# Ten idle products, wider bias products, an earlier activation table and a new order of work in a transformer layer

## The chip, the cores and the metric

The kernel runs on one core of one Trainium2 chip. The metric is the time of one execution on the device in microseconds (us), of which the median of three is taken. The core has TensorE (PE in the profile; PEld is its loading of weights), VectorE (DVE), ScalarE (ACT), GpSimd (POOL) and SyncE (SP), which issues all DMAs here. Each engine works through its own list of instructions in the order written; they meet only at semaphores.

## What is computed

The input x is 8 sequences of 512 tokens with 256 features (float32). Each is normalised, goes through an attention layer with its own feed-forward part, is added to the input, normalised again and goes through a second feed-forward part with ternary weights:

```python
u  = layernorm(layernorm(x)) * ln1_w + ln1_b
Q  = elu(u @ q_w.T + q_b) + 1; K = elu(u @ k_w.T + k_b) + 1; V = u @ v_w.T + v_b
a  = causal_linear_attention(Q, K, V) @ o_w.T + o_b
x1 = layernorm(x) + a
h  = gelu((layernorm(x1) * ln2_w + ln2_b) @ f1_w.T + f1_b)
y  = x + x1 + h @ f2_w.T + f2_b
g  = gelu(layernorm(y) @ ternary(W_fc).T)
out = y + (layernorm(g) * ln3_w + ln3_b) @ ternary(W_proj).T
```

`ternary(W)` compares W with a threshold that is half the mean of its absolute values. The result must be close to float32.

## The kernel before

One sequence is 4 tiles of 128 tokens; a "half" h is two of them. The weights stay on the core. For float32 accuracy most operands are held as a high part and a low part (`_hi` and `_lo`, rounded by ScalarE and subtracted by VectorE), and a product is three matmuls (`split3`, L207 to L209): hi times hi, lo times hi, hi times lo. Products that need no second part of one operand use two matmuls (`scores` L314 and L315, `fc` L416, `proj` L464). Some early ones are plain float32, which the trace shows as two instructions each.

For a sequence g the steps are these. VectorE takes the statistics of the first norm (`ln1_stats`), GpSimd the reciprocal roots (`ln1_rstd`), ScalarE normalises (`u_norm`), TensorE transposes (`tu`), ScalarE and VectorE split the transposed result (`u_hi`, `u_lo`). `qk_mm` makes Q and K, which `qk_max` (VectorE), `qk_exp` (ScalarE), `qk_sum` (VectorE) and `qk_hi`, `k_dup` and `qk_lo` finish; `scores` and `v_mm` follow; masks and splits (`ae_`, `ad_`, `af_`, `v_hi`, `v_lo`) lead to `attend`, one for each tile. `attn_out` on VectorE divides and adds the residual. The second norm (`ln2_stats`, `ln2_var`, `ln2_rstd`, `ln2_shift`, `z2_norm`) gives z, which `tz2` transposes; `z2_hi` and `z2_lo` split it. `f1(g, m)` for m = 0 to 7 makes a block of 128 hidden features in one of two banks; `gelu` and `h_hi` (ScalarE) and `h_lo` (VectorE) empty it, and `f1(g, m)` waits for `h_lo(g, m - 2)`. `f2(g, m)` sums up the second product; `f2h(7, m, h)` does so for one half alone in the last sequence. Then come the third norm (`y_sum`, `ln3_stats`, `ln3_rstd`, `ln3_shift`, `z3_norm`, `tz3`, `z3_hi`, `z3_lo`), the first ternary product (`fc(g, t, c)`, with `gelu3`), the fourth norm's statistics (`ln4_`), the transposes `tr` with `g_hi` and `g_lo`, the second ternary product `proj(g, h, q)` and `output`.

Before and between the first of these steps stands work on the weights. `wqk_hi`/`wqk_lo`, `wf1_hi`/`wf1_lo` and `wf2_hi`/`wf2_lo` split scaled weights; `wf1_lo` and `wf2_lo` (four parts each, L1247, L1251 and L1150) run on GpSimd. `wvo_mm` and `bvo` join the weights of value and output. `f1b` (L249) folds the second norm's bias into the bias of `f1` by 16 products of one column. `abs_part` (ScalarE, L554) sums the absolute values of the two ternary weights, `theta_sum` and `threshold` make the thresholds, `ternary` (VectorE, L827 and L829, four parts) writes the ternary weights. The raw W_fc lies in the tile `h3` whose half also holds the scaled weights of `wf1_lo`, so SyncE loads it (L191) only after the fourth `wf1_lo`; the raw W_proj (L193) waits for `f1b`.

The order of each engine's list is written out by hand: `first()` holds the weights' work, sequence 0 and the front part of sequence 1; `step(g)`, run for g = 1 to 5, holds the rest of sequence g, the end of g - 1 and the front of g + 1; `last()` ends with sequences 6 and 7. Only the order within an engine's list and the semaphores decide when something runs.

## Time and profile before

| | us |
|---|---|
| median of three executions | 462.28 (462.18 to 462.64) |
| the profiled execution | 463.76 |
| its span, from the first to the last instruction | 462.0 |
| TensorE busy in it | 445.3 |
| VectorE busy | 371.9 |
| ScalarE busy | 321.4 |
| GpSimd busy | 187.0 |
| mean granted clock of TensorE, as a share of full speed | 0.985 |

The profile is of one execution, whose own time stands 1.48 us above the median. Busy times of engines overlap. A row of the timeline gives the start, the time, the engine and line, the operation, and in brackets how long the engine sat idle before it and for whom. The time of a matmul includes its way through the array, which overlaps the next one, so the pace of a stream of matmuls is the distance of their starts.

### The profile page before, as it was taken

The page shows a single profiled execution, that of the slowest core. Times are in us where ns is not written, and L with a number is a line of the kernel's source. Part 1 is how long each engine was busy: PE and PEld are TensorE (multiplying, and loading weights), DVE is VectorE, ACT ScalarE, POOL GpSimd, SP SyncE. Part 2 cuts the span into 40 slices and gives each one's busy share as a digit, 9 for nine tenths or more (in the row PEclk, how much of TensorE's full clock was granted, in tenths as well). Part 3 has the DMA queues.
Part 4 walks back from the last instruction along what each step waited for, and adds up shares of the span by engine and source line. Part 5 has one row for each costly group of instructions (what it writes and reads, how often), then busy time and mean ns, then how long its engine had stood idle before and what let it go on. Part 6 is the DMA issues. An engine that isn't in the chain of part 4 may idle for free.

```text
span 462.0 us, 8924 instructions
## 1 busy us (share of the span) xinstructions
PE 445.3 (96%) x2980; PEld 402.0 (87%) x2980; DVE 371.9 (80%) x1212; ACT 321.4 (70%) x603; POOL 187.0 (40%) x188
## 2 busy tenths in 40 slices
...
GB/s 240 114 98 131 1 2 1 1 23 2 15 54 2 25 0 70 2 23 2 1 69 2 23 2 70 0 25 1 0 70 2 23 1 24 1 24 0 4 21 47
DMA packets 10061, 14.09 MB, mean 30 GB/s; under 512 B 800, under 2 KB 9120, under 8 KB 9504
## 3 DMA queue, kind: packets, MB, share of 16 engines
...
q8 instruction: 24, 0.39, 0.3%
...
## 4 chain that ended last, share of the span: by engine, by line
PE 83%; DVE 8%; issue 5%; POOL 2%; ACT 1%; DMA 1%; POOLq 0%; DVEq 0%; ACTq 0%
PE bank_f L416 13%; PE bank_p L464 11%; PE bank_f L207 6%; PE bank_f L208 6%; PE bank_f L209 6%; PE bank_y L208 6%; PE bank_y L209 6%; PE bank_y L207 6%; PE bank_y L430 5%; PE bank_a L207 4%; PE bank_a L209 4%; PE bank_a L208 4%; PE bank_a L215 3%; PE bank_f L215 2%; PE bank_a L314 1%
## 5 line engine op out<-in xcount | busy, mean ns | idle before, releaser
L1177 POOL TENSOR_TENSOR rs<-ve,neg_half 128x2 f32<-128x2 f32 x48 | 33.7, 702 | 201.3 <-DVE ve L860 199.8
L208 PE MATMUL bank_y<-wf_lo,h_hi 128*128 128x256 f32 x240 | 67.1, 280 | 0.0
L209 PE MATMUL bank_y<-wf_hi,h_lo 128*128 128x256 f32 x240 | 67.1, 280 | 0.0
L207 PE MATMUL bank_y<-wf_hi,h_hi 128*128 128x256 f32 x240 | 67.0, 279 | 0.0
L921 DVE TENSOR_TENSOR h_lo<-bank_f,h_hi 128x512 fp32r<-128x512 f32 x60 | 41.1, 688 | 28.2 <-ACT h_hi L674 28.1
L703 ACT ACTIVATE g_hi<-bank_y,vec 128x256 fp32r<-128x256 f32 x128 | 53.3, 482 | 12.8 <-PE bank_y L430 7.5
L464 PE MATMUL bank_p<-wpj_t,g_hi 128*128 128x256 f32 x240 | 60.9, 290 | 0.0
L1056 DVE SCALAR_TENSOR_TENSOR g_lo<-bank_y,vec,g_hi 128x256 fp32r<-128x256 f32 x128 | 55.3, 478 | 4.6 <-ACT g_hi L703 4.0
L464 PE MATMUL bank_p<-wpj_t,g_lo 128*128 128x256 f32 x240 | 58.3, 280 | 0.0
L666 ACT ACTIVATE bank_f<-bank_f,f_bias 128x512 f32<-128x512 f32 x64 | 42.1, 659 | 22.0 <-PE bank_f L209 21.6
L416 PE MATMUL bank_f<-wfc_t,z3T_hi 128*128 128x512 f32 x128 | 53.9, 421 | 0.7 <-DVE z3T_lo L921 0.7
L694 ACT ACTIVATE h<-bank_f 128x512 f32<-128x512 f32 x64 | 38.5, 602 | 21.6 <-PE bank_f L416 21.4
L207 PE MATMUL bank_f<-z2T_hi,wf_hi 128*128 128x512 f32 x128 | 53.1, 415 | 0.1
L416 PE MATMUL bank_f<-wfc_t,z3T_lo 128*128 128x512 f32 x128 | 51.6, 403 | 0.0
L208 PE MATMUL bank_f<-z2T_lo,wf_hi 128*128 128x512 f32 x128 | 51.2, 400 | 0.0
L209 PE MATMUL bank_f<-z2T_hi,wf_lo 128*128 128x512 f32 x128 | 50.9, 398 | 0.0
L207 PEld LDWEIGHTS bank_y<-wf_hi,h_hi 128*128 128x128 f32 x240 | 45.1, 188 | 1.1
L208 PEld LDWEIGHTS bank_y<-wf_lo,h_hi 128*128 128x128 f32 x240 | 45.1, 188 | 1.0
L464 PEld LDWEIGHTS bank_p<-wpj_t,g_lo 128*128 128x128 f32 x240 | 45.2, 188 | 0.4
L464 PEld LDWEIGHTS bank_p<-wpj_t,g_hi 128*128 128x128 f32 x240 | 45.2, 188 | 0.4
L209 PEld LDWEIGHTS bank_y<-wf_hi,h_lo 128*128 128x128 f32 x240 | 45.1, 188 | 0.0
L1042 DVE BATCH_NORM_STATS2 bn<-h 128x6 f32<-128x512 f32 x64 | 41.2, 682 | 3.3 <-ACT h L694 3.1
...
## 6 DMA issues: line engine op xcount, KB each, us to landing
...
h<-in_f SPq DMA_DIRECT2D x1, 1024.0 KB, 8.0
y_yc<-in_f SPq DMA_DIRECT2D x1, 1024.0 KB, 10.3
h<-in_fc SPq DMA_DIRECT2D x1, 1024.0 KB, 5.0
h<-in_pj SPq DMA_DIRECT2D x1, 1024.0 KB, 4.8
...
```

The source lines that it names most:

```text
L207: pe.matmul(ps, w[0], r[0], start=start, stop=False, skip_group_check=skip)
L208: pe.matmul(ps, w[0], r[1], start=False, stop=False, skip_group_check=skip)
L209: return pe.matmul(ps, w[1], r[0], start=False, stop=stop, skip_group_check=skip)
L416: mm = pe.matmul(bank_f[c][:], z3T[part][:, k, t * P:(t + 1) * P], wfc[:, k, c * 512:(c + 1) * 512], start=(k == 0 and part == 0), stop=(k ...
L464: mm = pe.matmul(bank_p[:, t * D:(t + 1) * D], gr[part][:, (8 * g + 4 * h + q) % RG, i, t * P:(t + 1) * P], wpj[:, m, :], start=(m == 0 an ...
L666: act.activation(bank_f[m % 2][:], bank_f[m % 2][:], ACT.Gelu, bias=f1_bias[:, m:m + 1]).then_inc(s["h_gelu"], 1)
L694: act.activation(h3[:, t, c * 512:(c + 1) * 512], bank_f[c][:], ACT.Gelu).then_inc(s["h3_ready"], 1)
L703: act.activation(gr[0][:, n % RG, i, :], bank_y[q % 2][:, i * D:(i + 1) * D], ACT.Copy, scale=ln3w_c[:, m:m + 1]).then_inc(s["g_hi"], 1)
L921: dve.tensor_tensor(dst, b, hi.bitcast(F32), ALU.subtract).then_inc(s[ready], 1)
L1042: dve.bn_stats(bn[3][:, t, 6 * c:6 * c + 6], h3[:, t, c * 512:(c + 1) * 512]).then_inc(s["ln4_bn"], 1)
L1056: dve.scalar_tensor_tensor(gr[1][:, n % RG, i, :], bank_y[q % 2][:, i * D:(i + 1) * D], ln3w_c[:, m:m + 1], gr[0][:, n % RG, i, :].bitcast ...
L1177: pool.tensor_tensor(rs[n][:, 2 * h:2 * h + 2], ve[n][:, 2 * h:2 * h + 2], neg_half[:, 0:2], ALU.pow).then_inc(s[f"ln{n + 1}_rs"], 1)
```

## The change

Five edits in code, and a new order of all four lists.

- `f1b` multiplies by its bias column repeated 96 times (`2 * BW`, BW = 48) in place of once; the result of block m is read from column 48 m.
- `fill`, a new step on TensorE between `bvo` and `scores(0)`: ten products of 512 columns into a bank that the next writer overwrites.
- `gelu_table`, a new step on ScalarE: a gelu of one column, which loads that function's table.
- In `first()`, VectorE takes `ln1_stats(1, 1)` between `qk_max(0)` and `qk_sum(0)`; ScalarE takes `k_dup(0)` ahead of `wvo_hi`, and `abs_part(0)` ahead of `z2_norm(0, 0)`; TensorE takes the transposes `tu(1, 0)` and `tu(1, 1)` between and behind the last `attend` of sequence 0 and `f1b` behind them; `qk_mm(1)` goes ahead of `f1(0, 0)`. On GpSimd `ln1_rstd(1, 1)` stands ahead of `wf1_lo(1)`, two parts of `wf2_lo` stay behind the second norm's `ln2_rstd(0, 0)` and `ln2_rstd(0, 1)`.
- `step(g)` and `last()` are put in another order; in `step` one `proj` in place of three stands between the value products and `attend(g + 1, 0)`, and in the last sequence the second half's `f2h` come behind all of the first half's, and `tz3(7, 0)` and `tz3(7, 1)` are set apart by two `proj`.

```diff
--- before.py
+++ after.py
...
+BW = 48
...
-        first_exp = sb("first_exp", [P, 1])
+        first_use = sb("first_use", [P, 2])
...
                 pe.wait_ge(s["v_lo"], 1)
                 for m in range(KH):
                     for k in range(KD):
-                        mm = pe.matmul(bank_y[0][:, m:m + 1], f1_raw[:, k, m * P:(m + 1) * P], ln2b_c[:, k:k + 1],
+                        mm = pe.matmul(bank_y[0][:, m * BW:(m + 2) * BW], f1_raw[:, k, m * P:(m + 1) * P],
+                                       ln2b_c[:, k:k + 1].to_broadcast([P, 2 * BW]),
                                        start=(k == 0), stop=(k == KD - 1))
...
+            def fill():
+
+                pe.wait_ge(s["wqk_hi"], KD)
+                pe.wait_ge(s["wf1_hi"], 1)
+                for _ in range(10):
+                    pe.matmul(bank_y[1][:], wqk[0][:, 0, :], wf1[0][:, 0, 0:512], start=True, stop=True)
...
@@ TensorE, first()
+                qkb(); tu(0, 0); tu(0, 1); wvo_mm(); qk_mm(0); bvo(); fill(); scores(0); v_mm(0, 0); v_mm(0, 1)
+                attend(0, 0); attend(0, 1); attend(0, 2); tu(1, 0); attend(0, 3); tu(1, 1); f1b(); tz2(0, 0)
+                tz2(0, 1); qk_mm(1); f1(0, 0); theta_sum(0); f1(0, 1); f1(0, 2); f2(0, 0); f1(0, 3); theta_sum(1)
+                f2(0, 1); f1(0, 4); f2(0, 2); f2(0, 3); f1(0, 5); cpj(); f1(0, 6); spread(); f2(0, 4); scores(1)
                 f1(0, 7); f2(0, 5); f2(0, 6); f2(0, 7); v_mm(1, 0); v_mm(1, 1); attend(1, 0); attend(1, 1)
+                tz3(0, 0); attend(1, 2); attend(1, 3); tz3(0, 1); fc(0, 0, 0); fc(0, 0, 1); fc(0, 1, 0); fc(0, 1, 1)
+                tr(0, 0, 0); fc(0, 2, 0); tr(0, 0, 1); fc(0, 2, 1); tz2(1, 0); fc(0, 3, 0); proj(0, 0, 0)
+                tr(0, 0, 2); tr(0, 0, 3); tz2(1, 1); fc(0, 3, 1); proj(0, 0, 1); tr(0, 1, 0)
@@ TensorE, step(g)
+                f1(g, 0); proj(g - 1, 0, 2); tu(g + 1, 0); f1(g, 1); tr(g - 1, 1, 1); proj(g - 1, 0, 3)
+                tu(g + 1, 1); f1(g, 2); tr(g - 1, 1, 2); tr(g - 1, 1, 3); proj(g - 1, 1, 0); f1(g, 3); qk_mm(g + 1)
+                f1(g, 4); f2(g, 0); f2(g, 1); f2(g, 2); f1(g, 5); f1(g, 6); f2(g, 3); scores(g + 1); f1(g, 7)
+                f2(g, 4); f2(g, 5); f2(g, 6); f2(g, 7); v_mm(g + 1, 0); proj(g - 1, 1, 1); v_mm(g + 1, 1)
+                attend(g + 1, 0); proj(g - 1, 1, 2); proj(g - 1, 1, 3); attend(g + 1, 1); tz3(g, 0)
+                attend(g + 1, 2); tz3(g, 1); attend(g + 1, 3); fc(g, 0, 0); fc(g, 0, 1); fc(g, 1, 0); fc(g, 1, 1)
+                tr(g, 0, 0); tr(g, 0, 1); fc(g, 2, 0); tz2(g + 1, 0); fc(g, 2, 1); fc(g, 3, 0); tr(g, 0, 2)
+                proj(g, 0, 0); tr(g, 0, 3); tz2(g + 1, 1); fc(g, 3, 1); proj(g, 0, 1); tr(g, 1, 0)
@@ TensorE, last(), from the last sequence on
...
+                proj(6, 0, 2); f1(7, 0); f1(7, 1); tr(6, 1, 1); tr(6, 1, 2); proj(6, 0, 3); f1(7, 2); f1(7, 3)
+                f2h(7, 0, 0); f2h(7, 1, 0); f1(7, 4); tr(6, 1, 3); f1(7, 5); f2h(7, 2, 0); f1(7, 6); proj(6, 1, 0)
+                f1(7, 7); f2h(7, 3, 0); f2h(7, 4, 0); f2h(7, 0, 1); f2h(7, 1, 1); f2h(7, 5, 0); f2h(7, 6, 0)
+                f2h(7, 7, 0); f2h(7, 2, 1); f2h(7, 3, 1); f2h(7, 4, 1); f2h(7, 5, 1); f2h(7, 6, 1); f2h(7, 7, 1)
+                proj(6, 1, 1); tz3(7, 0); proj(6, 1, 2); proj(6, 1, 3); tz3(7, 1); fc(7, 0, 0); fc(7, 0, 1)
...
-                act.activation(first_exp[:], neg_half[:, 0:1], ACT.Exp).then_inc(s["tables"], 1)
+                act.activation(first_use[:, 0:1], neg_half[:, 0:1], ACT.Exp).then_inc(s["tables"], 1)
+
+            def gelu_table():
+                act.activation(first_use[:, 1:2], neg_half[:, 0:1], ACT.Gelu).then_inc(s["tables"], 1)
 
...
@@ ScalarE, first()
+                tables(); u_norm(0, 0); u_norm(0, 1); wqk_hi(); ln3_hi(); u_hi(0, 0); u_hi(0, 1); wf1_hi(0)
+                wvo_copy(); wf1_hi(1); wf1_hi(2); qk_exp(0); wf1_hi(3); qk_hi(0); k_dup(0); wvo_hi(); n1(0)
+                ae_hi(0); af_hi(0); v_hi(0, 0); ad_hi(0); v_hi(0, 1); u_norm(1, 0); u_norm(1, 1); wf2_hi(0)
+                u_hi(1, 0); wf2_hi(1); gelu_table(); wf2_hi(2); u_hi(1, 1); abs_part(0); z2_norm(0, 0)
+                z2_norm(0, 1); z2_hi(0, 0); z2_hi(0, 1); abs_part(1); wf2_hi(3); gelu(0, 0); h_hi(0, 0); abs_part(2)
+                gelu(0, 1); h_hi(0, 1); abs_part(3); gelu(0, 2); h_hi(0, 2); gelu(0, 3); h_hi(0, 3); qk_exp(1)
+                gelu(0, 4); h_hi(0, 4); qk_hi(1); rows(); k_dup(1); gelu(0, 5); h_hi(0, 5); n1(1); gelu(0, 6)
+                h_hi(0, 6); gelu(0, 7); h_hi(0, 7); ae_hi(1); af_hi(1); ad_hi(1); v_hi(1, 0); v_hi(1, 1)
+                z3_norm(0, 0); spread_copy(); z3_hi(0, 0); z3_norm(0, 1); z3_hi(0, 1); gelu3(0, 0, 0)
+                gelu3(0, 0, 1); gelu3(0, 1, 0); z2_norm(1, 0); gelu3(0, 1, 1); gelu3(0, 2, 0); g_hi(0, 0, 0)
+                g_hi(0, 0, 1); z2_hi(1, 0); z2_norm(1, 1); gelu3(0, 2, 1); g_hi(0, 0, 2); z2_hi(1, 1)
...
-                dve.tensor_tensor(f1_bias[:], bank_y[0][:, 0:KH], f1b_c, ALU.add).then_inc(s["f1_bias_ready"], 1)
+                dve.tensor_tensor(f1_bias[:], bank_y[0][:, 0:KH * BW:BW], f1b_c, ALU.add).then_inc(s["f1_bias_ready"], 1)
...
@@ VectorE, first()
+                n1_ve(0); u_odd(0, 1); wide_cols(); wqk_lo(); qk_bias_add(); u_lo(0, 0); n1_shift(0); u_lo(0, 1)
+                ln1_stats(1, 0); qk_max(0); ln1_stats(1, 1); qk_sum(0); wvo_add(); qk_lo(0); n1_ve(1); wvo_lo()
+                ln1_shift(1, 0); ae_mask(0); ad_mask(0); af_mask(0); ln1_shift(1, 1); ae_lo(0); af_lo(0); v_lo(0, 0)
+                ad_lo(0); v_lo(0, 1); attn_out(0, 0); attn_out(0, 1); ln2_stats(0, 0); ln2_stats(0, 1)
+                ln2_var(0, 0); u_lo(1, 0); attn_out(0, 2); attn_out(0, 3); ln2_stats(0, 2); ln2_stats(0, 3)
+                ln2_var(0, 1); ln2_shift(0, 0); z2_odd(0, 0); ln2_shift(0, 1); z2_odd(0, 1); u_lo(1, 1)
+                f1_bias_add(); z2_lo(0, 0); z2_lo(0, 1); qk_max(1); ln3_lo(); n1_shift(1); threshold(0); h_lo(0, 0)
+                ternary(0); h_lo(0, 1); ternary(1); h_lo(0, 2); threshold(1); h_lo(0, 3); ternary(2); ternary(3)
+                qk_sum(1); h_lo(0, 4); selectors(); qk_lo(1); h_lo(0, 5); ln1_stats(2, 0); af_mask(1)
+                ln1_stats(2, 1); h_lo(0, 6); ad_mask(1); ae_mask(1); h_lo(0, 7); n1_ve(2); ae_lo(1); ad_lo(1)
+                af_lo(1); y_sum(0, 0); ln3_stats(0, 0); y_sum(0, 1); v_lo(1, 0); ln3_shift(0, 0); v_lo(1, 1)
+                ln3_stats(0, 1); attn_out(1, 0); ln3_shift(0, 1); attn_out(1, 1); ln2_stats(1, 0); z3_lo(0, 0)
+                attn_out(1, 2); z3_lo(0, 1); ln2_stats(1, 1); ln2_stats(1, 2); ln2_var(1, 0); ln1_shift(2, 0)
+                attn_out(1, 3); ln2_shift(1, 0); n1_shift(2); ln2_stats(1, 3); ln2_var(1, 1); ln1_shift(2, 1)
+                ln2_shift(1, 1); g_lo(0, 0, 0); g_lo(0, 0, 1); ln4_stats(0, 0); z2_lo(1, 0); g_lo(0, 0, 2)
+                z2_lo(1, 1); ln4_stats(0, 1); ln4_var(0, 0); ln4_shift(0, 0)
...
@@ VectorE, step(g), around the next sequence's attention
...
+                ln4_shift(g - 1, 1); h_lo(g, 6); ad_mask(g + 1); h_lo(g, 7); ad_lo(g + 1); ae_lo(g + 1); y_sum(g, 0)
+                ln3_stats(g, 0); y_sum(g, 1); v_lo(g + 1, 0); ln3_stats(g, 1); ln3_shift(g, 0); attn_out(g + 1, 0)
+                ln3_shift(g, 1); v_lo(g + 1, 1); output(g - 1, 1); attn_out(g + 1, 1); ln2_stats(g + 1, 0)
+                z3_lo(g, 0); ln2_stats(g + 1, 1); z3_lo(g, 1); ln2_var(g + 1, 0); attn_out(g + 1, 2)
...
@@ VectorE, last(), the end
+                h_lo(7, 6); ln4_stats(6, 3); ln4_var(6, 1); h_lo(7, 7); ln4_shift(6, 1); y_sum(7, 0)
+                ln3_stats(7, 0); ln3_shift(7, 0); z3_odd(7, 0); y_sum(7, 1); ln3_stats(7, 1); z3_lo(7, 0)
+                ln3_shift(7, 1); z3_odd(7, 1); output(6, 1); z3_lo(7, 1); ln4_stats(7, 0); ln4_stats(7, 1)
...
@@ GpSimd, first()
+                consts(); ln1_rstd(0, 0); ln1_rstd(0, 1); n1_rstd(0); wf1_lo(0); ln1_rstd(1, 0); ln1_rstd(1, 1)
+                wf1_lo(1); wf1_lo(2); n1o(0); wf1_lo(3); wf2_lo(0); ln2_rstd(0, 0); wf2_lo(1); ln2_rstd(0, 1)
+                wf2_lo(2); n1_rstd(1); wf2_lo(3); xpb(0); xs(0); ln1_rstd(2, 0); n1o(1); ln3_rstd(0, 0)
+                ln1_rstd(2, 1); ln3_rstd(0, 1); ln2_rstd(1, 0); n1_rstd(2); ln2_rstd(1, 1); y_cpj(0); ln4_rstd(0, 0)
+                correct(0, 0); xpb(1); xs(1)
...
```

## Rows read from the trace of the kernel before

**Rows 1.** Windows, one period: us, us; busy (count) PE, PEld, DVE, ACT, POOL; clock; DMA
```profile
333.51:386.40 52.89, 52.89 (x367) 48.26 (x366) 43.87 (x147) 38.75 (x73) 21.60 (x23) 1.00 0.07 21
```

**Rows 2.** Windows, stretches in which TensorE waits or its clock is low
```profile
16.79:19.34 2.55, 0.00 (x1) 0.01 (x1) 2.29 (x5) 2.45 (x5) 2.47 (x4) 0.99 0.00 0
19.34:22.70 3.36, 3.36 (x12) 3.17 (x13) 2.67 (x12) 2.47 (x5) 3.02 (x3) 0.50 0.00 0
...
33.00:39.80 6.80, 6.62 (x25) 5.69 (x26) 6.01 (x21) 5.09 (x11) 5.68 (x6) 0.50 0.43 155
...
69.90:73.00 3.10, 1.87 (x13) 1.45 (x13) 3.03 (x16) 1.51 (x3) 2.02 (x4) 1.00 0.00 0
...
435.37:439.15 3.78, 2.15 (x14) 1.41 (x13) 3.57 (x8) 2.19 (x4) 1.60 (x2) 1.00 0.08 28
439.15:442.60 3.45, 3.45 (x10) 2.69 (x9) 0.86 (x3) 1.19 (x2) 1.28 (x1) 0.51 0.14 48
```

**Rows 3.** Timeline of TensorE in the front: start, us, what, [idle before]
```profile
13.76 0.39 PE L208 MATMUL bank_p<-uT_lo,wqk_hi 128*128 128x512 f32 x1
13.99 0.40 PE L209 MATMUL bank_p<-uT_hi,wqk_lo 128*128 128x512 f32 x1
...
15.75 1.03 PE L240 MATMUL bank_a<-xa 128*128 128x256 f32 x4
...
29.59 3.73 PE L249 MATMUL bank_y<-vec,h 128*128 128x1 f32 x32
...
42.96 0.51 PE L207 MATMUL bank_f<-z2T_hi,wf_hi 128*128 128x512 f32 x1
```

**Rows 4.** Timeline of VectorE in the front
```profile
15.90 0.70 DVE L939 SCALAR_TENSOR_TENSOR bank_p<-bank_p,qk_relu 128x512 f32<-128x512 f32 x1 [0.73 <-ACT bank_p L611]
...
19.92 0.74 DVE L873 BATCH_NORM_STATS2 bn<-x_odd 128x6 f32<-128x256 f32 x2
...
21.04 0.21 DVE L878 TENSOR_SCALAR ve<-mv 128x1 f32<-128x1 f32 x2
...
39.98 2.19 DVE L829 SCALAR_TENSOR_TENSOR wfc_t<-h,theta,y_yc 128x1024 fp32r<-128x1024 f32 x1
...
45.16 1.28 DVE L829 SCALAR_TENSOR_TENSOR wfc_t<-h,theta,y_yc 128x1024 fp32r<-128x1024 f32 x1
```

**Rows 5.** Timeline of GpSimd in the front
```profile
14.63 1.04 POOL L1247 TENSOR_TENSOR h<-h,vec 128x512 f32<-128x512 f32 x1
...
16.98 0.70 POOL L1164 TENSOR_TENSOR rs<-ve,neg_half 128x2 f32<-128x2 f32 x1
...
20.38 2.52 POOL L1197 TENSOR_TENSOR xa<-xa,rows_b 128x512 f32<-128x512 f32 x2 [0.34 <-ACT xa L571]
```

**Rows 6.** Timeline of SyncE's queue: the load of W_fc is issued
```profile
25.30 0.34 SPq L191 DMA_DIRECT2D h<-in_fc  x1
```

**Rows 7.** The page's part on DMAs: the same load, KB, us to landing
```profile
h<-in_fc SPq DMA_DIRECT2D x1, 1024.0 KB, 5.0
```

**Rows 8.** Timeline of ScalarE in the front
```profile
32.03 1.06 ACT L554 ACTIVATE g_hi<-h 128x1024 fp32r<-128x1024 f32 x1
...
33.09 0.59 ACT L571 ACTIVATE z<-xa,sh,rs 128x256 f32<-128x256 f32 x1
...
39.59 1.28 ACT L666 ACT_TABLE_LOAD   x1
40.89 0.66 ACT L666 ACTIVATE bank_f<-bank_f,f_bias 128x512 f32<-128x512 f32 x1
```

**Rows 9.** Timeline of VectorE, sequence 1: from the last f2 to the value split
```profile
67.28 0.69 DVE L1022 TENSOR_TENSOR y_yc<-bank_y,y_yc 128x512 f32<-128x512 f32 x1 [0.37 <-PE bank_y L209]
...
69.87 0.68 DVE L921 TENSOR_TENSOR v_lo<-bank_a,v_hi 128x512 fp32r<-128x512 f32 x1
```

**Rows 10.** The chain that ended last: three `proj` in a row in one period
```profile
121.91 2.80 PE bank_p L464 x24
```

**Rows 11.** Timeline of TensorE: one `tz3` of the last sequence
```profile
435.94 0.65 PE L215 MATMUL bank_f<-ident,z 128*128 128x128 f32 x4 [0.29 <-ACT z L571]
```

More of the change, by code:

```diff
@@ L470, in first @@
             def first():
-                qkb(); tu(0, 0); tu(0, 1); wvo_mm(); qk_mm(0); bvo(); scores(0); v_mm(0, 0); v_mm(0, 1)
-                attend(0, 0); attend(0, 1); attend(0, 2); attend(0, 3); f1b(); theta_sum(0); tz2(0, 0); tz2(0, 1)
-                tu(1, 0); tu(1, 1); f1(0, 0); f1(0, 1); qk_mm(1); f1(0, 2); f1(0, 3); f2(0, 0); theta_sum(1)
-                f2(0, 1); f2(0, 2); f1(0, 4); f2(0, 3); f1(0, 5); cpj(); f1(0, 6); spread(); scores(1); f2(0, 4)
+                qkb(); tu(0, 0); tu(0, 1); wvo_mm(); qk_mm(0); bvo(); fill(); scores(0); v_mm(0, 0); v_mm(0, 1)
```

170 lines of the change are left out of this document (57 added, 113 removed).

## The prediction

> **What bounds the kernel now.** I read the busy shares first, then windows over the span, then TensorE's timeline where a window showed idle time or a low clock. In the five periods from 121.91 to 386.40 us TensorE is busy for all of each period, 52.9 us [rows 1]; the last stands there, all five are alike. A new order cannot shorten them, since it holds the same products; it can only lengthen them. What can be won lies in the front and in the tail, and is of two kinds.
>
> The first is the clock. The granted clock is 0.50, the 1.2 GHz level, from 19.34 to 22.70, after 2.55 us in which TensorE had no product; from 33.00 to 39.80, after the bias products, which issue without a gap but with one column each; and from 439.15 to 442.60, after 3.78 us of which 2.15 were busy [rows 2, 3]. At the 2.4 GHz level the same work would take half as long, so the ceilings are 3.36/2 = 1.7, 6.62/2 = 3.3 and 3.45/2 = 1.7 us, 6.7 in all. The second is waiting: 3.78 - 2.15 = 1.6 us at the last third norm, 3.10 - 1.87 = 1.2 us at sequence 1's attention [rows 2]. The 7.1 us before the first product, ahead of all changed work, stay.
>
> **The ten products.** One product of 512 columns follows another in 13.99 - 13.76 = 0.23 us [rows 3], so ten take 2.3 us, or 4.6 at the low level. They fit the hole. `bvo` can start behind `qk_mm` at 13.99 + 0.23 = 14.2, since ScalarE now copies its operand ahead of two weight splits; of its eight instructions four take 1.03 [rows 3], so it ends at about 16.2. The products fill 16.2 to 18.5. Their direct price is nothing while `scores(0)` starts later than that; without this cover it is 2.3 us.
>
> `scores(0)` does start later, even later than before. `ln1_stats(1, 1)` takes 21.04 + 0.21 - 19.92 = 1.3 us [rows 4] and now stands between `qk_max` and `qk_sum`. `qk_max` starts as before, when `qk_mm` ends (TensorE runs without a gap up to there, so what moves on VectorE and ScalarE ahead of it changes nothing), and leaves VectorE at 15.90 - 0.73 = 15.2; the statistics run to 16.4. So `qk_sum` starts at 16.4 in place of 15.9 [rows 4], and the chain behind it, and the scores, come 0.5 us later: 19.8 in place of 19.3. Does the clock hold over 18.5 to 19.8? It stayed at 1.00 through 69.90 to 73.00, a stretch with 1.2 us idle, and fell behind 435.37 to 439.15 with 1.6 [rows 2]. The hole here is 1.3 us, nearer to the first; I take that it holds. Then scores and values give back 1.7 us, and `attend(0, 0)` starts some 1.7 us earlier.
>
> **What the second norm makes of that.** Nothing of it is left when z is transposed, by a new wait. On GpSimd `ln1_rstd(1, 1)` now stands ahead of `wf1_lo(1)`. Its input is ready at 16.5, but GpSimd is free of `wf1_lo(0)` at 14.63 and of `ln1_rstd(1, 0)` 0.70 later [rows 5], at 15.3, so it idles 1.2 us with all weight splits queued behind. From 17.2 come two `wf1_lo` at 16.98 - 14.63 = 2.35 us, `n1o(0)` at 2.5, and the fourth `wf1_lo` [rows 5]: 17.2 + 4.7 + 2.5 + 2.35 = 26.7. SyncE issues the load of W_fc behind that one, at 26.7 in place of 25.3 [rows 6]; it lands 5.0 us later [rows 7], at 31.8. ScalarE has `abs_part(0)`, which reads it, in front of `z2_norm(0, 0)`. It takes 33.09 - 32.03 = 1.1 us and its readout 0.2 [rows 8], so z2 starts at 33.0, just as before [rows 8], though the norm itself is ready at about 31.7. Two `wf2_lo` behind the norm's roots cost nothing: `f2` needs the last part past 41, and it is done by 38.4. SyncE's next load, W_proj, waits for `f1b` and comes no later than before.
>
> `f1b`, now behind the transposes of sequence 1, lies in 29.0 to 32.6, and TensorE waits 1.0 us for z. Wider products show nowhere in this trace. One column costs 3.73/32 = 0.12 us per instruction; 256 columns cost 1.03/4 = 0.26 with the last one's way out [rows 3], so `f1b` takes 3.7 to 8.2 us; below 3.7 is out, since it loads the same weights as often. I take 3.7: four transposes of 128 columns in 0.65 us, way out and all [rows 11], are no slower, and 96 columns are fewer. At 8.2 the start of `f1` would move from 36.2 to about 39.
>
> **From z to the end of the front.** z2's first half is ready 0.6 us after 33.0 [rows 8]: `tz2` at 33.65 and, for the second, 34.15, each 0.65 [rows 11]; then ScalarE with 0.6 and VectorE with 0.7 [rows 8, 9]: `f1(0, 0)` starts at 36.2, with `qk_mm(1)`, six products of 0.23, done in the gap. `f1(0, 0)` takes 1.4 us, the way out, gelu (0.66 [rows 8]), rounding (0.6) and subtraction (0.7) 2.2 with their hand-overs: `f1(0, 2)` starts at 39.9, where it started at 42.96 [rows 3]. That is 3.1 us, from full clock, from two transposes moved ahead, and from the gelu table, whose load (1.28 us [rows 8]) now lies ahead of ScalarE's wait for W_fc; without that wait it would put 1.5 us with its one-column gelu in front of z2. Then `h_lo(0, 1)` stands behind `ternary(0)`. Beside GpSimd's work that took 2.19 us in place of 1.28 [rows 4], and does so again, as `xpb` and `xs` run from 38.4: `f1(0, 3)` waits 0.7 us, of which 0.5 is loss. The later ternary parts run uncontended, as `n1o(1)` moves behind them. At sequence 1's attention an earlier `v_lo(1, 1)` saves about 0.2 of the 1.2 us. Front: 3.1 - 0.5 + 0.2 = 2.8 us.
>
> ScalarE's table, row against rule. The gelu follows its load at once: 39.59 + 1.28 = 40.87, start 40.89 [rows 8]. The Trainium skill (ScalarE: Activation LUTs, What ACT_TABLE_LOAD costs) adds about 1.38 us of draining to each switch. By that `abs_part(0)` would start 0.7 us later and the forecast would rise by as much; the trace does not agree, and I leave it out.
>
> **The tail.** Before, both halves' products end together, and three `proj` (2.80 us [rows 10]) are all that covers two chains of sum, statistics, root, shift, norm. A chain is 0.7 for the sum, 1.3 for the statistics, 0.7 for the root, 0.3 for the shift and 0.6 for the norm [rows 4, 5, 8, 9], with hand-overs 3.9 us. Now the first half's products end 4.2 us earlier (six `f2h` of six products at 2.80/24 = 0.117 [rows 10]), which hides its chain. The second half's is covered by one `proj`, one transpose and two `proj`, 3.3 us, so `tz3(7, 1)` waits about 0.7, and `fc(7, 0, 1)` some 0.5 for `z3_lo(7, 1)`, with `output(6, 1)` ahead of it on VectorE. Idle time falls from 1.6 (some 2.0 if counted from the start of the last product's way out) to 1.2, as in the stretch at 69.90 where the clock stayed. So 0.7 of waiting and 1.7 of clock: 2.4 us.
>
> **The sum.** 2.8 + 2.4 = 5.2 us off; against the profiled execution, 463.76 - 5.2 = 458.6 (span 456.8); the same saving from the median of 462.28 gives 457.1 us.
>
> **Rivals.** (1) The clock falls in the front all the same, behind the ten or the wide products: no row shows wide fp32 products in a row at full clock, and no row a hole between 1.2 and 1.6 us. Low from 33 on as before, it costs `qk_mm(1)` 1.4 and the first `f1` another 0.6: 459.1. For it: the clock stayed low from 33.00 while TensorE was busy for 6.62 of 6.80 us [rows 2]. The Trainium skill (TensorE: Matmul & The Clock Gate, What's actually happening) says that the monitor's window runs freely and does not restart with the kernel; by that a hole of this size could cost the clock in one execution and not in another, which a single trace cannot show. It also names idling as what lowers the clock; here it fell behind bias products issued without a gap [rows 2, 3].
> (2) The clock falls in the tail only: 457.1 + 1.7 = 458.8.
> (3) The change does not do what it says: the clock falls at all three places, and order alone counts: in the front two `tu` of 0.44 moved into earlier work less the 0.5 by which the scores come later, 0.4, and 0.7 in the tail: 462.28 - 1.1 = 461.2.
> (4) Slower: the period gains a wait. In `step` one `proj` in place of three stands between the value products and `attend(g + 1, 0)`, so the cover shrinks by 2.80 x 2/3 = 1.9 us [rows 10]. VectorE needs 69.87 + 0.68 - 67.28 = 3.3 us from `y_sum` to the end of `v_lo` [rows 9], plus 0.2 for the hand-over; TensorE has 12 + 8 + 12 products of 0.117 [rows 10], 3.7 us. The margin is 0.2 us. Were these VectorE steps stretched as the ternary one was (2.19/1.28), the wait would be 3.5 x 0.7 - 0.2 = 2.2 us in each of six sequences: 457.1 + 13 = 470; it passes the old time from 0.9 us a sequence on. Against it: GpSimd runs only the root there.
>
> **How the numbers follow.** Chances: forecast 0.52 (455.6 to 458.4), (1) 0.20, (2) 0.12, (3) 0.09, (4) 0.07. The range 455.0 to 460.2 takes in the forecast, (1) and (2), and leaves out (4), most of (3) and the ends. A measurement of this kernel can tell about 0.2% (0.9 us) from no change. Faster, below 461.4: the forecast, (1), (2) and a third of (3), which at 461.2 lies on the edge, 0.87; within 0.2%: the rest of (3), 0.06; slower: (4), 0.07.
>
> **What would show it.** Right: clock 1.00 from 12.5 on, ten products between 16 and 19, `scores(0)` at 19.8, W_fc issued at 26.7, ScalarE waiting for it, `f1(0, 2)` at 39.9, periods of 52.9, no low clock near the end. Wrong: a clock of 0.50 anywhere behind 13 us before the last product, an `f1b` over 5 us, W_fc landing before 31, a period over 53.2.

## The result and the profile after

| | before | changed | ratio (95% interval) |
|---|---|---|---|
| median, us | 462.25 (461.75 to 462.64, 6 executions) | 459.67 (459.25 to 460.45, 6) | 0.9935 (0.9922 to 0.9948) |
| the same again, in a later session | 463.40 (461.84 to 464.06, 9) | 459.88 (459.01 to 460.34, 5) | 0.9920 (0.9908 to 0.9933) |
| profiled execution, us | 463.76, span 462.0 | 459.38, span 457.6 | |
| mean granted clock in it | 0.985 | 1.000 | |

The change saves 2.6 us by the first pair of medians and 3.5 by the second, where 5.2 were forecast, and 4.4 us between the two profiled executions. First the windows of the changed kernel, which answer to [rows 1, 2]; columns as there. From above: a period, the ten products, the hole behind them, the scores and values, `f1b`, the first `f1`, the third norm's wait in the tail and what follows it.

```profile
232.67:285.49 52.82, 52.82 (x366) 48.31 (x365) 43.77 (x148) 38.94 (x73) 21.29 (x21) 1.00 0.06 21
15.29:17.94 2.65, 2.65 (x12) 1.85 (x10) 2.23 (x9) 2.07 (x4) 1.69 (x3) 1.00 0.02 6
17.94:19.55 1.61, 0.00 (x1) 0.00 (x1) 1.40 (x3) 1.53 (x4) 1.53 (x3) 1.00 0.00 0
19.55:23.00 3.45, 3.45 (x26) 3.37 (x27) 3.24 (x14) 3.07 (x7) 3.37 (x4) 1.00 0.00 0
28.91:32.62 3.71, 3.71 (x34) 3.55 (x32) 3.37 (x17) 3.41 (x7) 2.44 (x4) 1.00 0.47 199
33.00:39.80 6.80, 6.08 (x29) 4.40 (x29) 6.36 (x17) 5.37 (x10) 4.49 (x5) 1.00 0.44 155
...
431.26:434.90 3.64, 2.88 (x26) 2.68 (x25) 3.34 (x13) 1.20 (x2) 0.93 (x2) 1.00 0.00 0
434.90:438.30 3.40, 2.92 (x14) 2.08 (x13) 1.48 (x3) 1.70 (x3) 0.00 (x0) 1.00 0.21 77
```

The clock column reads 1.00 in every line; the three stretches at 0.50 of [rows 2] are gone. TensorE's timeline shows where the products of [rows 3, 11] lie now: the ten products, the scores, `f1b`, the second `tz2`, `f1(0, 0)`, `f1(0, 2)`, `f1(0, 3)`, then `tz3(7, 1)` and `fc(7, 0, 1)` of the tail.

```profile
15.29 2.65 PE L313 MATMUL bank_y<-wf_hi,wqk_hi 128*128 128x512 f32 x10
...
19.55 0.50 PE L323 MATMUL bank_f<-q_stack,k_stack 128*128 128x512 f32 x1 [1.61 <-DVE k_lo L933]
...
28.91 3.71 PE L250 MATMUL bank_y<-vec,h 128*128 128x96 f32 x32
...
33.89 0.63 PE L216 MATMUL bank_f<-ident,z 128*128 128x128 f32 x4 [0.20 <-DVE z L914]
...
35.93 0.50 PE L208 MATMUL bank_f<-z2T_hi,wf_hi 128*128 128x512 f32 x1
...
39.70 0.50 PE L208 MATMUL bank_f<-z2T_hi,wf_hi 128*128 128x512 f32 x1 [0.48 <-DVE h_lo L933]
...
44.19 0.50 PE L208 MATMUL bank_f<-z2T_hi,wf_hi 128*128 128x512 f32 x1 [1.42 <-DVE h_lo L933]
...
434.49 0.66 PE L216 MATMUL bank_f<-ident,z 128*128 128x128 f32 x4 [0.76 <-ACT z L583]
...
436.56 0.50 PE L425 MATMUL bank_f<-wfc_t,z3T_hi 128*128 128x512 f32 x1 [0.48 <-DVE z3T_lo L933]
```

What stands behind the two waits in the front: VectorE from the first `h_lo` through `ternary(0)` (L839 and L841) to the second (compare [rows 4]), then GpSimd's `ln1_rstd(1, 1)`, and ScalarE's table load, `abs_part(0)` and z2 (compare [rows 5, 8]).

```profile
38.96 0.68 DVE L933 TENSOR_TENSOR h_lo<-bank_f,h_hi 128x512 fp32r<-128x512 f32 x1
39.56 1.74 DVE L839 TENSOR_SCALAR y_yc<-h,theta 128x1024 f32<-128x1024 f32 x1
41.33 2.20 DVE L841 SCALAR_TENSOR_TENSOR wfc_t<-h,theta,y_yc 128x1024 fp32r<-128x1024 f32 x1
43.46 0.68 DVE L933 TENSOR_TENSOR h_lo<-bank_f,h_hi 128x512 fp32r<-128x512 f32 x1
```

```profile
16.28 0.70 POOL L1175 TENSOR_TENSOR rs<-ve,neg_half 128x2 f32<-128x2 f32 x1 [0.96 <-DVE ve L890]
```

```profile
28.45 1.28 ACT L532 ACT_TABLE_LOAD   x1
...
31.34 1.06 ACT L566 ACTIVATE g_hi<-h 128x1024 fp32r<-128x1024 f32 x1 [0.29 <-DMA h<-in_fc]
...
32.39 1.08 ACT L583 ACTIVATE z<-xa,sh,rs 128x256 f32<-128x256 f32 x2
```

To see where the time went, take the starts of `fc(1, 0, 0)` and `fc(5, 0, 0)` in each trace and the end of the span. The second trace of the kernel before is from the first experiment, the second one of the changed kernel from `e_after`.

| us | before, [rows 1 to 11] | before, again | changed | changed, again |
|---|---|---|---|---|
| start to `fc(1, 0, 0)` | 129.03 | 129.53 | 126.95 | 127.93 |
| four periods | 211.61 | 211.55 | 211.35 | 211.29 |
| `fc(5, 0, 0)` to the end | 121.41 | 119.92 | 119.34 | 119.36 |
| span | 462.05 | 461.00 | 457.64 | 458.58 |

So the front gave 2.1 us in the first pair and 1.6 in the second, the four periods 0.26, and the end 2.1 or 0.6. The 1.5 us between these last two is the tail's low clock, which the second trace of the kernel before does not have. Part of the front's figure is there before any changed product: `qk_mm(0)`, up to which TensorE's list is the same in both kernels, begins at 12.63 and 12.92 in the two traces of the kernel before and at 12.17 and 12.64 in the two of the changed one. Counted from there the front gave 1.6 and 1.3 us.

### The profile page after: what moved, and what is told of

It is laid out like the page before. It is cut to its first block, busy times and chain, and to the rows that moved or that the text cites. A ratio compares the mean times of both kernels' runs of the same rounds, so it can differ in the third digit from the quotient of the medians.

```text
span 457.6 us, 8944 instructions
## 1 busy us (share of the span) xinstructions
PE 441.3 (96%) x2990; PEld 399.6 (87%) x2990; DVE 372.4 (81%) x1212; ACT 323.0 (71%) x604; POOL 187.1 (41%) x188
## 4 chain that ended last, share of the span: by engine, by line
PE 83%; issue 5%; DVE 4%; POOL 2%; DMA 2%; ACT 1%; SPq 1%; POOLq 0%; ACTq 0%
PE bank_f L425 13%; PE bank_p L473 11%; PE bank_y L208 6%; PE bank_y L209 6%; PE bank_y L439 6%; PE bank_y L210 6%; PE bank_f L208 5%; PE bank_f L209 5%; PE bank_f L210 5%; PE bank_a L208 4%; PE bank_a L210 4%; PE bank_a L209 4%; PE bank_a L216 2%; DMA x_odd<-in_x 2%; PE bank_f L216 2%
## 5 line engine op out<-in xcount | busy, mean ns | idle before, releaser
L706 ACT ACTIVATE h<-bank_f 128x512 f32<-128x512 f32 x64 | 37.7, 598 | 20.3 <-PE bank_f L425 19.8
```

The lines of the kernel that those rows point to most:

```text
L706: act.activation(h3[:, t, c * 512:(c + 1) * 512], bank_f[c][:], ACT.Gelu).then_inc(s["h3_ready"], 1)
```

## The experiments

Ratios compare with the kernel before in the same session; "full" counts the executions with a mean granted clock of 0.999 or 1.000.

| kernel | ratio (95%) | full | median span of these / of the others, us |
|---|---|---|---|
| `e_before`: before, unchanged | 1.0002 (0.9990 to 1.0013) | 0 of 11 | - / 461.2 |
| `e_wide`: before, wide bias products | 0.9975 (0.9961 to 0.9989) | 5 of 12 | 458.6 / 460.7 |
| `e_fill`: before, ten products | 0.9998 (0.9988 to 1.0008) | 0 of 12 | - / 460.7 |
| `e_both`: before, both | 0.9955 (0.9942 to 0.9968) | 4 of 5 | 459.0 / 460.9 |
| `e_nofill`: changed, no ten products | 0.9978 (0.9968 to 0.9989) | 0 of 12 | - / 460.0 |
| `e_narrow`: changed, one column | 0.9960 (0.9945 to 0.9974) | 0 of 7 | - / 459.1 |
| `e_notable`: changed, no early gelu | 0.9932 (0.9917 to 0.9947) | 6 of 6 | 457.9 / - |
| `e_oldlast`: changed, old last() | 0.9951 (0.9934 to 0.9968) | 6 of 7 | 458.4 / 460.3 |
| `e_after`: changed, unchanged | 0.9920 (0.9908 to 0.9933) | 5 of 5 | 458.2 / - |
| `e_abs`: changed, abs_part(0) behind z2 | 0.9941 (0.9928 to 0.9955) | 5 of 5 | 458.9 / - |
| `e_hlo`: changed, h_lo(0, 1) first | 0.9923 (0.9910 to 0.9936) | 4 of 5 | 457.8 / 459.1 |
| `e_best`: changed, four moves | 1.0064 (1.0050 to 1.0077) | 0 of 5 | - / 464.9 |

**The same kernel, eleven times more.** No edit.

> The kernel before, unchanged, to see what its executions have in common. Theory A (fixed loss, the forecast's): the three stretches at low clock cost the same 6.7 us in every execution, so every execution shows a mean granted clock of 0.985, as the profiled one did (462.0 x 0.015 = 6.9 us lost), and the 1.48 us between the profiled execution and the median have nothing to do with the clock. Theory B (loose loss): the same list of instructions loses a different amount to the clock in each execution; a median execution (462.25, span about 460.5) then has a clock of 0.988, and span - (1 - clock) x span is the same for all, 455.1 us (462.0 - 6.9).

Theory A falls. Over all 68 timed executions of the kernel before in these sessions the mean clock is 0.985 in 8 (median span 461.8), 0.988 or 0.989 in 37 (461.3), 0.992 or 0.993 in 22 (460.8) and 0.995 in one (460.0). The profile that the prediction read is of the slowest kind. Theory B holds only in its first half: the clock's loss is loose, but span and clock do not trade one for one, since 0.993 against 0.985 should be 3.7 us and is 1.0. Some of the low stretches are covered. The tail shows the looseness best. The window of the third norm's wait and the one behind it, here, in `e_fill` and in `e_oldlast`, all with the old order there (compare the last two rows of [rows 2]):

```profile
435.85:439.60 3.75, 2.13 (x14) 1.38 (x13) 3.54 (x8) 2.17 (x4) 1.57 (x2) 1.00 0.08 27
439.60:443.05 3.45, 3.45 (x16) 2.48 (x15) 1.91 (x6) 1.79 (x3) 1.29 (x1) 1.00 0.14 49
```

```profile
434.75:438.43 3.68, 2.06 (x13) 1.36 (x12) 3.46 (x8) 2.18 (x4) 1.58 (x2) 1.00 0.06 20
438.43:441.84 3.41, 3.41 (x9) 2.64 (x9) 0.88 (x2) 1.09 (x2) 1.29 (x1) 0.50 0.16 57
```

```profile
433.19:436.94 3.75, 2.12 (x14) 1.38 (x13) 3.54 (x8) 2.16 (x4) 1.57 (x2) 1.00 0.08 28
436.94:440.40 3.46, 3.46 (x17) 2.48 (x16) 1.92 (x6) 1.80 (x3) 1.29 (x1) 1.00 0.14 48
```

Busy and idle time agree within a few hundredths, yet the clock falls behind the wait in [rows 2] and in `e_fill`, and stays in the other two. The Trainium skill (TensorE: Matmul & The Clock Gate, What's actually happening) says that the activity monitor's window runs freely and does not start anew with the kernel; these rows agree with it, but do not show that it is the reason.

**Each code edit in the old order.**

```diff
 e_wide: before, with the changed f1b (96 columns) and f1_bias_add
 e_fill: before, with
-  bvo(); scores(0)
+  bvo(); fill(); scores(0)
 e_both: both of these
```

> The kernel before with the wider bias products alone (96 columns in place of one), in the old order. If the number of columns decides whether the clock holds behind them: no low clock from 33 to 40 us, f1b still about 3.7 us, and a gain between 2.0 us (qk_mm(1) 1.4 and the first f1 0.6, what the forecast's first rival put on that stretch) and 3.3 us (half of 6.62 us busy): 459.0 to 460.3. If the clock falls there for another reason (the hole behind the products, or what came before): no gain, 462.2. If wider products cost their columns (0.26 us each in place of 0.112, 8.2 us): slower, 464 or more.

> The kernel before with the ten idle products alone, in the old order. Forecast: the clock stays at 1.00 from 19 to 23 us, scores(0) and the value products give back 1.7 us, but nothing of it is left at z2, which waits for the load of W_fc behind GpSimd's weight splits, so 462.2 (within 0.4). Rival: the 1.7 us pass through to the end, 460.5. Rival: the products end too early or too late for the hole, the clock falls all the same and the scores start up to 2.3 us later: 462.2 to 464.5.

> The kernel before with both code edits (wide bias products and ten idle products) in the old order: what the clock alone is worth, without a new order. By the forecast: the tail's low clock stays (1.7), the front gains what the wide products gain, 2.0 to 3.3, and nothing for the idle ones: 459.0 to 460.3, so that the new order is worth 2.4 us in the tail and little in the front. Rival: the order is worth nothing or less, then this comes out at or below the changed kernel's 459.67.

The wide products hold the clock behind them and take no longer than the narrow ones (3.71 us), but in the order before this does not bring `f1(0, 2)` forward. The window behind them in `e_wide`; then TensorE, `f1(0, 0)` and `f1(0, 2)`; then VectorE with `ternary(0)` and the first `h_lo`:

```profile
33.60:40.40 6.80, 5.51 (x31) 4.43 (x32) 6.45 (x22) 5.42 (x9) 5.68 (x6) 1.00 0.43 155
```

```profile
37.44 0.50 PE L208 MATMUL bank_f<-z2T_hi,wf_hi 128*128 128x512 f32 x1 [0.54 <-DVE z2T_lo L923]
...
43.21 0.51 PE L208 MATMUL bank_f<-z2T_hi,wf_hi 128*128 128x512 f32 x1 [1.30 <-DVE h_lo L923]
```

```profile
38.98 1.35 DVE L829 TENSOR_SCALAR y_yc<-h,theta 128x1024 f32<-128x1024 f32 x1
40.36 2.20 DVE L831 SCALAR_TENSOR_TENSOR wfc_t<-h,theta,y_yc 128x1024 fp32r<-128x1024 f32 x1
42.48 0.68 DVE L923 TENSOR_TENSOR h_lo<-bank_f,h_hi 128x512 fp32r<-128x512 f32 x1
```

`f1(0, 2)` starts at 43.21 at full clock and started at 42.96 at half [rows 3]: VectorE is busy with `ternary(0)` until 42.48, and ScalarE loads the gelu table (39.41 to 40.69), whatever TensorE's clock is. What the wide products do bring there, 0.9975, comes from the executions that keep the clock everywhere, 5 of 12, which are 2.1 us shorter. The ten products alone bring nothing (0.9998), as forecast for them; both together bring 0.9955, more than the two apart. That fits low stretches that hide a part of each other's price, though with 5 of 12 and 4 of 5 executions at full clock a part of it can be chance.

The median spans side by side say the same. In the kernel before they fall by 0.5 us with each step of the mean clock, from 461.8 (0.985) to 461.3 (0.988 or 0.989) to 460.8 (0.992 or 0.993). In `e_wide` they are 460.7 where something is still low and 458.6 where nothing is: the last low stretch is worth 2.1 us. Why it is worth more than 1.7, half of the 3.41 us that it lasts in the trace of `e_wide`, is not shown. And with the clock held everywhere the old order needs 458.6 (`e_wide`) or 459.0 (`e_both`), the changed kernel 458.1 over its 11 executions: most of what the change saves is that no execution loses the clock.

In the trace of `e_both` the clock stays at 1.00 over the first hole (0.93 us) and is low from 33.99 to 37.40, behind a wait of 1.48 us for the sums of W_fc; wide products alone do not always keep it.

**Each code edit taken out of the new order.** The same edits the other way round.

> The changed kernel without the ten idle products. Theory A (forecast): the clock falls at the hole ahead of scores(0), as at 19.34 before, in every execution; the scores and value products lose 1.7 us, but z2 waits for W_fc anyway (its abs_part ends at 32.39, the norm is ready at 31.7), so 0.7 is hidden and 1.0 passes: ratio to the kernel before 0.9957, about 460.6. Theory B (the clock is lost by chance): executions of two kinds, mean clock 1.000 with the time of the changed kernel and 0.996 or less with 1.0 to 2.1 us more (2.1 is the distance of the two kinds in the kernel before with wide products). Rival: the products only fill idle time, nothing changes, 0.9935.

> The changed kernel with the bias products one column wide, as before. The clock should fall behind them in every execution, as it did in two traces of the kernel before (32.96 to 39.79 and 33.59 to 40.42). Theory A (forecast): that stretch is exposed, and f1(0, 0), f1(0, 1) and qk_mm(1) lose 2.0 to 3.3 us: ratio 0.998 to 1.001. Theory C: it was not the clock that held f1(0, 2) back; in the old order f1(0, 2) starts at 43.2 at full clock (wide products) and at 43.0 at half clock, since VectorE has ternary(0) in front of h_lo(0, 0) and ScalarE the table load. In the new order those two are out of the way, so the low clock should now be exposed here: same 2.0 to 3.3 in this kernel, though nothing in the old order. If it is hidden here too, 0.9935.

Without the ten products the clock was low in every execution, and the price is 0.0043 to 0.0058 in ratio, 2.0 to 2.7 us, or 1.9 by the median spans (460.0 against 458.1 over all 11): more than theory A's 1.0, and not the two kinds of theory B. Windows of the hole and of what follows it, then z2's first half on ScalarE:

```profile
16.05:19.71 3.66, 0.00 (x1) 0.00 (x0) 3.07 (x10) 2.99 (x6) 3.18 (x4) 0.94 0.00 0
19.71:26.06 6.35, 6.35 (x26) 6.16 (x27) 3.83 (x15) 3.79 (x8) 6.19 (x6) 0.50 0.00 0
```

```profile
34.95 0.59 ACT L583 ACTIVATE z<-xa,sh,rs 128x256 f32<-128x256 f32 x1
```

The clock is low for the whole way from the scores to the attention, and z2 starts at 34.95 in place of 32.39 (33.39 in the trace of `e_after`). With one-column products the clock was low in all 7 executions, in the trace from 31.18 to 38.01; `f1(0, 2)` starts at 41.17, and `f1(0, 0)` at 37.08 in place of 35.93. That trace was ahead by then (`scores(0)` at 19.12, not 19.55): counted from `scores(0)`, `f1(0, 0)` comes 1.6 us and `f1(0, 2)` 1.9 us later than in the changed kernel.

```profile
31.18:38.01 6.83, 6.83 (x26) 6.06 (x26) 4.68 (x12) 4.76 (x9) 3.98 (x4) 0.50 0.43 155
```

```profile
41.17 0.50 PE L208 MATMUL bank_f<-z2T_hi,wf_hi 128*128 128x512 f32 x1 [0.49 <-DVE h_lo L932]
```

In the new order this low clock is exposed: 0.0025 to 0.0040, 1.2 to 1.9 us, or 1.0 by the median spans, under both theories' 2.0 to 3.3. The order on top of both edits is worth 0.9955 less 0.9935 or 0.9920, 0.9 to 1.6 us, and 0.9 by the median spans of the executions at full clock (459.0 against 458.1).

**The early gelu.**

```diff
-  wf2_hi(1); gelu_table(); wf2_hi(2)
+  wf2_hi(1); wf2_hi(2)
```

> The changed kernel without the early gelu, so that its table is loaded in front of gelu(0, 0), as before. Forecast: the load's 1.28 us then stands on ScalarE between f1(0, 0)'s end (37.5) and h_lo(0, 0), and ScalarE had 0.92 us idle there, but only because it waited for f1(0, 0) itself; the load is issued with the gelu, behind the same wait, so all 1.28 us pass to f1(0, 2) and, through ternary(0), to f1(0, 3): ratio 0.9963, about 460.9. Rival: the load is taken while ScalarE waits for f1(0, 0), 0.92 us of it are hidden: 0.9943. Rival: fully covered by VectorE's ternary(0): 0.9935.

0.9932: worth nothing. The expectation had the load behind the gelu's wait; ScalarE runs it ahead of that wait. The load on ScalarE, then `f1(0, 2)` and `f1(0, 3)`:

```profile
36.30 1.28 ACT L678 ACT_TABLE_LOAD   x1
```

```profile
39.66 0.50 PE L208 MATMUL bank_f<-z2T_hi,wf_hi 128*128 128x512 f32 x1 [0.87 <-DVE h_lo L933]
...
43.76 0.50 PE L208 MATMUL bank_f<-z2T_hi,wf_hi 128*128 128x512 f32 x1 [1.03 <-DVE h_lo L933]
```

The load begins at 36.30, while `f1(0, 0)`, begun at 35.51, still runs. It adds 0.39 us to the first wait (0.87 against 0.48) and takes it from the second (1.03 against 1.42), so at `f1(0, 3)` nothing is left.

**The tail.** The functions `last()` of all five engines are those of before.

> The changed kernel with the last two sequences in the old order on all five engines. Theory A (forecast): the tail gives up its 2.4 us in every execution, 0.7 of waiting and 1.7 of clock: ratio 0.9987, about 462.0. Theory B: the clock is lost there only in some executions (in three traces in the old order the wait at the last third norm is the same, yet two of them stay at 1.00 behind it): executions at mean clock 1.000 with 0.4 us more than the changed kernel (idle time and hand-overs of the tail 2.77 us against 2.37), and others at 0.996 with 1.9 us more; the median between 460.0 and 461.5.

Theory B: 6 of 7 executions keep the clock, with 458.4 us, 0.3 more than the changed kernel's 458.1; the one at 0.996 has 460.3. By the ratios, low execution included, the old tail costs 0.0016 to 0.0031, 0.7 to 1.4 us. The forecast's 2.4 us in every execution is not there.

**The changed kernel again, and the wait for W_fc.**

```diff
-  u_hi(1, 1); abs_part(0); z2_norm(0, 0); z2_norm(0, 1); z2_hi(0, 0); z2_hi(0, 1); abs_part(1)
+  u_hi(1, 1); z2_norm(0, 0); z2_norm(0, 1); z2_hi(0, 0); z2_hi(0, 1); abs_part(0); abs_part(1)
```

> The changed kernel again, for its spread and as the base of the three below. If the ten products and the wide products hold the clock in every execution: mean clock 1.000 or 0.999 in all, spans of 457.5 to 458.7, ratio 0.9935. If they hold it only mostly: single executions at 0.996, about 2 us longer (as 460.7 against 458.6 in the kernel before with wide products).

> The changed kernel with abs_part(0), which waits for W_fc, moved behind z2's four steps on ScalarE. Forecast: W_fc is what z2 waits for, its first half could start at 31.8 in place of 32.4 and all that follows 0.6 us earlier: ratio 0.9922. Rival: z2's second half is bound by VectorE and GpSimd (its root ends at 32.36, its shift at 32.72, z2_odd(0, 1) at 33.74, and TensorE waits for that one at 33.89), and the removed wait is worth 0 to 0.1 us: 0.9935. The new wait of the forecast would then be there, but cost nothing.

All 11 executions of the changed kernel have a mean clock of 0.999 or 1.000, with spans of 457.3 to 458.7. Without the wait for W_fc nothing is gained; the kernel is rather slower, by 0.0021 or 1.0 us against `e_after` (the intervals overlap by a little), by 0.8 in the median span against all 11. VectorE's `z2_odd` and TensorE's second `tz2`, `f1(0, 3)` and `f1(0, 4)`:

```profile
33.14 0.98 DVE L914 TENSOR_SCALAR z<-xa,rs,sh 128x256 f32<-128x256 f32 x1
```

```profile
34.26 0.63 PE L216 MATMUL bank_f<-ident,z 128*128 128x128 f32 x4 [0.67 <-DVE z L914]
...
44.54 0.51 PE L208 MATMUL bank_f<-z2T_hi,wf_hi 128*128 128x512 f32 x1 [1.20 <-DVE h_lo L933]
...
48.45 0.50 PE L208 MATMUL bank_f<-z2T_hi,wf_hi 128*128 128x512 f32 x1 [0.60 <-DVE h_lo L933]
```

The second `tz2` waits for VectorE, not for ScalarE, as it did in the changed kernel (0.20 at 33.89). The load was not the last thing that z2 waited for: counted from `scores(0)`, `f1(0, 0)` starts after 16.35 us here and after 16.38 in the changed kernel. The price comes later and by way of three engines. ScalarE reaches the last weight split, `wf2_hi(3)`, only behind both sums (37.71 in place of 36.09); GpSimd waits 3.42 us for it in place of 2.18, and its additions `xpb(0)` and `xs(0)` end at 46.70 in place of 44.67; so the second half of `ternary(1)` on VectorE now lies beside them. `xs(0)` and that half, here and then in the changed kernel:

```profile
42.76 3.94 POOL L1229 TENSOR_TENSOR y_yc<-y_yc,xa 128x512 f32<-128x512 f32 x2
45.60 2.19 DVE L841 SCALAR_TENSOR_TENSOR wfc_t<-h,theta,y_yc 128x1024 fp32r<-128x1024 f32 x1
```

```profile
40.71 3.96 POOL L1229 TENSOR_TENSOR y_yc<-y_yc,xa 128x512 f32<-128x512 f32 x2
45.25 1.28 DVE L841 SCALAR_TENSOR_TENSOR wfc_t<-h,theta,y_yc 128x1024 fp32r<-128x1024 f32 x1
```

Counted from `scores(0)`, `f1(0, 3)` is no later than in the changed kernel (24.59 and 24.64), `f1(0, 4)`, which had not waited there, is 0.7 us later, and `fc(1, 0, 0)` 0.8 (`scores(0)` at 19.95 and 19.55, `fc(1, 0, 0)` at 128.19 and 126.95): that is the whole price.

**The wait at f1(0, 3).**

```diff
 e_hlo, VectorE
-  h_lo(0, 0); ternary(0); h_lo(0, 1); ternary(1); h_lo(0, 2)
+  h_lo(0, 0); h_lo(0, 1); ternary(0); ternary(1); h_lo(0, 2)
 e_best: also VectorE  ternary(2); h_lo(0, 4); ternary(3)
   TensorE  f1(0, 5); f1(0, 6); cpj(); f2(0, 4); spread()
   GpSimd   xpb(0); ln1_rstd(2, 0); xs(0); n1o(1)
```

> The changed kernel with h_lo(0, 1) in front of ternary(0) on VectorE. The wait of 1.42 us at f1(0, 3) goes. Theory D: it passes to the end, ratio 0.9904. Rival: VectorE's list is the bound there; it now idles about 1.5 us for h_hi(0, 1) ahead of the ternary weights, which end later, and cpj, which started 0.6 us after the last of them, and f1(0, 6), which started 0.3 us after h_lo(0, 4), take the 1.4 us back: 0.993 to 0.994.

> The same, with three more moves that take the load off VectorE's list: GpSimd's xs(0) behind ln1_rstd(2, 0), so that the ternary parts run beside no more than xpb(0) (their stretch was 1.9 us in the changed kernel: 1.74 and 2.20 in place of 0.76 and 1.28), h_lo(0, 4) ahead of ternary(3), and cpj behind f1(0, 6). If VectorE's list is the bound behind f1(0, 3), 1.0 to 1.4 us pass to the end: ratio 0.9905 to 0.9914, about 458.4 where the changed kernel has 459.6. If something else is: 0.9935.

In `e_hlo` the wait at `f1(0, 3)` is gone and stands at `f1(0, 4)`, with 1.81 us, behind the two ternary parts; the ratio is that of `e_after`. VectorE's list is the bound, as the rival said, though it shows at `f1(0, 4)`, earlier than `cpj` and `f1(0, 6)`, where the rival placed it. In this trace the clock is at 0.50 from 48.36 to 51.77, behind that wait; it is the one execution of five with a mean clock below 0.999.

```profile
47.23 0.50 PE L208 MATMUL bank_f<-z2T_hi,wf_hi 128*128 128x512 f32 x1 [1.81 <-DVE h_lo L933]
```

`e_best` failed by a wait that had been overlooked: `n1(1)` on ScalarE overwrites what `xs(0)` reads, so it waited 5.37 us for the moved step, two gelus and roundings behind it waited too, and `f2` for them. VectorE's `ternary(0)`, ScalarE's `n1(1)`, TensorE's `f2`:

```profile
42.88 0.74 DVE L839 TENSOR_SCALAR y_yc<-h,theta 128x1024 f32<-128x1024 f32 x1
43.66 1.29 DVE L841 SCALAR_TENSOR_TENSOR wfc_t<-h,theta,y_yc 128x1024 fp32r<-128x1024 f32 x1
```

```profile
63.74 2.07 ACT L583 ACTIVATE xa<-x_odd,sh,rs 128x256 f32<-128x256 f32 x4 [5.37 <-POOL y_yc L1229]
```

```profile
67.76 0.58 PE L208 MATMUL bank_y<-wf_hi,h_hi 128*128 128x256 f32 x1 [5.04 <-DVE h_lo L933]
```

It settles one thing: with GpSimd idle, `ternary(0)` takes 0.74 and 1.29 us in place of 1.74 and 2.20. A version faster than the changed kernel was not found.

## Why the prediction was right or wrong

The time, 459.67, lies inside the range, and the direction is right. That it lies inside is partly luck: the forecast's own band ended at 458.4, and the range reached up to 460.2 to take in rivals (1) and (2), at 459.1 and 458.8, neither of which occurred. The saving is 2.6 to 3.5 us in place of 5.2. Three steps account for most of it, and the first two overlap.

- **The tail's clock, 1.7 us.** Against a median execution this is the largest miss. It was read as a fixed loss from one trace; it changes from one execution to the next. Of five traces with the old tail order and the old front order it is lost in two (before, `e_fill`) and kept in three (`e_before`, `e_wide`, `e_both`); in `e_oldlast` it may be lost in the one execution of seven that has a low clock. Of the waiting, 0.7 us were forecast; from `fc(5, 0, 0)` to the end the pair that keeps the clock differs by 0.6, of which one or two periods at 0.065 each are some 0.1, so the waiting itself is worth 0.4 to 0.5. The new waits, 0.76 at `tz3(7, 1)` and 0.48 at `fc(7, 0, 1)`, are those forecast (0.7 and 0.5).
- **"The same saving from the median".** The saving was worked out from an execution at 0.985, where 59 of 68 have 0.988 or 0.989, or 0.992 or 0.993. Between the two profiled executions 4.4 us of the forecast 5.2 were there, 2.1 of the tail's 2.4 among them; the rest of the gap to the medians is that step. It is not to be added to the first one: the profiled execution lost the clock in all three places, and which of them a median execution loses is not known. Rival 1 quoted that a single trace cannot show this; the sum did not draw the consequence for the kernel before.
- **`f1(0, 3)`, 0.5 us of loss.** It waits 1.42 us, not 0.7: the first half of `ternary(0)` was stretched as well (1.74 for 0.76); only the second half had been priced from [rows 4]. In both kernels `xpb(0)` ran beside it, but in the changed one the second of its two additions began 0.1 us ahead of that half (39.47 and 39.56), in the kernel before 0.2 us behind it (39.34 and 39.18), and there it was the addition that took longer (1.74). By then the 3.3 us at `f1(0, 2)` have shrunk to 1.7: TensorE is through with these two blocks and `f2(0, 0)` at 45.7, where it was at 47.4. Forecast up to here were 3.1 - 0.5 = 2.6, so 0.9 us are missing. `e_hlo` shows that the order alone cannot mend this.

Right in number, wrong in cause: `f1(0, 2)` came at 39.70, forecast 39.9 (and at 40.67 in the trace of `e_after`, so that the closeness is partly luck). The early gelu's share in it is nothing by `f1(0, 3)` (`e_notable`), and the full clock alone would not have moved it either (`e_wide`, 43.21): the new order puts threshold and `h_lo(0, 0)` ahead of `ternary(0)`, and only then does the clock count (`e_narrow`). And "nothing of it is left when z is transposed" is wrong. The ten products' 1.7 us were written off to the wait for W_fc. That wait is there as described, GpSimd idle for 0.96 (1.2 forecast), ScalarE for 0.29, z2 at 32.39 (33.0). But another chain, the norm's second half over VectorE, ends as late (`e_abs`), and it is as early as it is because of the clock: without the products z2 comes 1.6 to 2.6 us later (`e_nofill`, 34.95 against 33.39 and 32.39). So the front's 2.8 had the new order and the clock in it, but credited to the wrong edits; what is missing of it (1.6 to 2.1 measured, 1.3 to 1.6 from `qk_mm(0)` on) is, for 0.9 us, the longer wait at `f1(0, 3)`; the rest is open.

Right: W_fc issued at 26.59 (26.7); the ten products fill 2.65 us, `scores(0)` at 19.55 (19.8) behind a hole of 1.61 (1.3) over which the clock held in 11 of 11 executions; `f1b` at 3.71, the lower bound taken; W_proj and the late `wf2_lo` without a price; periods of 52.82, a little under the forecast's 52.9. Rival 1 and rival 2 did not occur in the changed kernel, rival 3 is excluded by `e_nofill` and `e_narrow`, and the slower rival 4 by the periods: the margin of 0.2 us at `attend(g + 1, 0)` was enough. The Trainium skill's draining after a table load (ScalarE: Activation LUTs, What ACT_TABLE_LOAD costs), left out of the sum, is not seen here either: the early load ends at 28.45 + 1.28 = 29.73, and its gelu starts at 29.75.

Open: the new order without both edits was not run. For the timed executions only the mean clock is known, not where it was low. Why the median of the kernel before stood at 462.25 in one session and 463.40 in another is not explained.
